# Centred tokens accumulated under the mixed heads in PSUM, and a plain mean of the mixed tokens

### Which function is being tuned?

```python
x = x + xattn(layernorm(x), ctx, ctx, Wq, bq, Wk, bk, Wv, bv, Wo, bo)   # 16 heads, 2048 context rows
x = x + attn(layernorm(x), W_Q, W_K, W_V)
x = x + ffn(layernorm(x), W_r, W_k, W_v, mu_r, mu_k)

def attn(x, W_Q, W_K, W_V):          # per token: the 16 heads are mixed with each other
    Q, K, V = ((x @ W.T).reshape(B, L, 16, 32) for W in (W_Q, W_K, W_V))
    sK = softmax(swapaxes(K, -1, -2), axis=-1)          # over the 16 heads
    tran_V = einsum('bldh,blhe->blde', sK, V)
    return einsum('blhd,blde->blhe', softmax(Q, axis=-1), tran_V).reshape(B, L, d)

def ffn(x, W_r, W_k, W_v, mu_r, mu_k):
    x_prev = shift_right_by_one_token(x)
    r = sigmoid((mu_r * x + (1 - mu_r) * x_prev) @ W_r.T)
    k = (mu_k * x + (1 - mu_k) * x_prev) @ W_k.T
    return r * (square(relu(k)) @ W_v.T)

def layernorm(x): return (x - mean(x)) / sqrt(var(x) + 1e-5)
```

### Which lines change?

The three bf16 parts of `cen` are put into banks 5 and 6 by products with the identity, each token's columns repeated for the four quadrants of partitions, and the head products are accumulated on top of them (start=False). The banks then hold centred tokens plus mixed heads. Each quadrant is copied out of them once, by VectorE (two) and ScalarE (two, and the last token), into `x2`, where VectorE added before. The mean of the third layer norm is a product of `x2` with the averaging matrix and a reduction; the sums, the masked sums and `share` are gone. The residual is completed later by adding the first block's mean back. The two fillers between the transposes and the head by head products are gone, and the four ahead of the transposes have become two. The last token's products stand behind the second group's. The value bias of the cross attention's second half is added at the last feature tile and not at the first. `shares` of the key mix is done in two halves. Declarations of tiles and semaphores are left out here.

```diff
@@ -462,19 +457,19 @@
                 if h == 0 and kt % 2 == 0:
                     pe.wait_ge(S["u_act"] if kt == 0 else S["u_dve"], 1)
                 banks = ((4, 6), (4, 5))[h]
-                if h and kt == 0:
+                if h and kt == KT - 1:
                     pe.wait_ge(S["acc_scaled"], 1)
                     for i in range(MPH):
                         m = h * MPH + i
                         pe.matmul(ps[:, banks[i], 0:GC], bv_rows[:, m * P:m * P + P], acc[h][:, 0, i * GC:(i + 1) * GC],
-                                  start=True, stop=False)
+                                  start=False, stop=False)
                 for i in range(MPH):
                     if h:
 
                         pe.wait_ge(S["u_dve"], kt + 2 + (i if kt == KT - 1 else 0))
                     m = h * MPH + i
                     last = pe.matmul(ps[:, banks[i], 0:GC], w_sb["wv"][:, kt, m * P:m * P + P], u_sb[:, h, kt, i * GC:(i + 1) * GC],
-                                     start=h == 0 and kt == 0, stop=kt == KT - 1)
+                                     start=kt == 0, stop=kt == KT - 1)
                 if kt == KT - 1:
                     last.then_inc(S["o_mm"], 1)
 
@@ -585,7 +580,6 @@
             variances(1, 1)
             pe.wait_ge(part_set["w_q"], 4)
             pe.wait_ge(last_set["w_q"], 2)
-            pe.wait_ge(S["x1_set"], 2)
             project_parts(2, "w_q", cen_parts).then_inc(S["proj_q"], 1)
 
             pe.wait_ge(S["km_set"], 1)
@@ -600,7 +594,15 @@
             pe.matmul(ps[:, 7, 0:KT * TQ], const[:, C_GROUP, :], ek[:, :, :].rearrange("p m t -> p (m t)"),
                       start=True, stop=True).then_inc(S["ksum_mm"], 1)
             project(4, w_sb["w_v"], cen, range(2, KT)).then_inc(S["proj_v"], 1)
-            stay_busy(4, 6)
+            pe.wait_ge(S["k_top"], 1)
+            same = upper(const[:, C_ID:C_ID + 1, :])[:, 0, :]
+            for part in range(PARTS):
+                under = upper(cen_parts[:, part, :, 0:NG * TG]).rearrange("p m t -> p t m").unsqueeze(2)
+                pe.matmul(ps[:, 5, :], same, under.to_broadcast([P, NG * TG, HPT, KT]), start=part == 0, stop=False)
+            stay_busy(2, 6)
+            for part in range(PARTS):
+                under = upper(cen_parts[:, part, :, TQ - 1:TQ]).rearrange("p m t -> p t m")
+                pe.matmul(ps[:, 6, 0:H], same, under.to_broadcast([P, HPT, KT]), start=part == 0, stop=False)
 
             pe.wait_ge(S["v_rows_t"], HPT)
             v_flat = v_t[0:HD, :, :, :].rearrange("p t j m -> p (t j m)")
@@ -610,8 +612,6 @@
                 n = P if g < NG else H
                 last = pe.transpose(ps[0:n, 1, g * HD:(g + 1) * HD], v_flat[:, g * P:g * P + n], const[0:HD, C_ID, 0:HD])
             last.then_inc(S["vt_mm"], 1)
-            stay_busy(2, 0)
-
             pe.wait_ge(S["rows_zero"], 2)
             pe.wait_ge(S["k_rows"], HPT)
             pe.wait_ge(S["q_rows"], HPT)
@@ -620,24 +620,25 @@
                                  q_flat[:, g * GW:(g + 1) * GW], start=True, stop=True)
                 if g % 2:
                     last.then_inc(S["g_mm"], 1)
-            pe.matmul(ps[0:H, 4, 0:H], k_flat[:, NG * P:NG * P + H], q_flat[:, NG * GW:NG * GW + H],
-                      start=True, stop=True).then_inc(S["g_mm"], 1)
+                if g == 1:
+                    pe.matmul(ps[0:H, 4, 0:H], k_flat[:, NG * P:NG * P + H], q_flat[:, NG * GW:NG * GW + H],
+                              start=True, stop=True).then_inc(S["g_last_mm"], 1)
 
             pe.wait_ge(S["v_copied"], 2)
             for g in range(NG):
                 if g % 2 == 0:
                     pe.wait_ge(S["g_set"], g // 2 + 1)
                 last = pe.matmul(ps[:, 5, g * P:(g + 1) * P], v_rows[:, g, :, :].rearrange("p j e -> p (j e)"), g_m[:, g, :],
-                                 start=True, stop=True)
+                                 start=False, stop=g == NG - 1)
+                if g == 1:
+                    pe.wait_ge(S["g_last_set"], 1)
+                    pe.matmul(ps[:, 6, 0:H], v_rows[0:H, NG, :, :].rearrange("p j e -> p (j e)"), g_last[0:H, 0:H],
+                              start=False, stop=True).then_inc(S["h_last_mm"], 1)
             last.then_inc(S["h_mm"], 1)
-            pe.wait_ge(S["g_last_set"], 1)
-            pe.matmul(ps[:, 6, 0:H], v_rows[0:H, NG, :, :].rearrange("p j e -> p (j e)"), g_last[0:H, 0:H],
-                      start=True, stop=True).then_inc(S["h_mm"], 1)
-
-            pe.wait_ge(S["share_set"], 2)
-            pe.matmul(ps[:, 0, 0:TQ - 1], avg[:, :], share[:, 0:TQ - 1], start=True, stop=True)
-            pe.matmul(ps[:, 0, TQ - 1:TQ], avg[0:H, :], share[0:H, TQ - 1:TQ], start=True, stop=True).then_inc(S["h_mean"], 1)
-
+
+            pe.wait_ge(S["x2_set"], HPT // 2)
+            pe.wait_ge(S["x2_act"], HPT + HPT // 2)
+            feature_means(0, x2[:, :, :]).then_inc(S["mean_mm"], 1)
 
             stay_busy(5, 7)
             pe.wait_ge(in_w["f_k"], 16)
@@ -645,6 +646,7 @@
             pe.wait_ge(S["mix_k"], 1)
             project(2, w_sb["f_k"], xmix[:, 0, :, :], range(1), range(KT // 2))
             variances(2, 1)
+            pe.wait_ge(S["mix_k"], 2)
             project(2, w_sb["f_k"], xmix[:, 0, :, :], range(1), range(KT // 2, KT))
             project(2, w_sb["f_k"], xmix[:, 0, :, :], range(1, KT)).then_inc(S["k_mm"], 1)
             pe.wait_ge(last_set["f_r"], 2)
@@ -817,13 +819,18 @@
                            .to_broadcast([P, NG, HPT, HD]), ACT.Copy).then_inc(S["v_copied"], 1)
             act.activation(v_rows[0:H, NG, :, :], ps[0:H, 1, NG * HD:(NG + 1) * HD].unsqueeze(1)
                            .to_broadcast([H, HPT, HD]), ACT.Copy).then_inc(S["v_copied"], 1)
-            act.wait_ge(S["g_mm"], NG // 2 + 1)
+            act.wait_ge(S["g_last_mm"], 1)
             act.activation(g_last[0:H, :], ps[0:H, 4, 0:H], ACT.Copy).then_inc(S["g_last_set"], 1)
 
-            act.wait_ge(S["h_mm"], 2)
+            act.wait_ge(S["h_last_mm"], 1)
             for j in range(HPT):
-                act.activation(o_last[HD * j:HD * (j + 1), :, 0], ps[HD * j:HD * (j + 1), 6, j * KT:(j + 1) * KT],
-                               ACT.Copy).then_inc(S["o_last_set"], 1)
+                o = slice(HD * j, HD * (j + 1))
+                act.activation(x2[o, :, TQ - 1], ps[o, 6, j * KT:(j + 1) * KT], ACT.Copy).then_inc(S["x2_act"], 1)
+            act.wait_ge(S["h_mm"], 1)
+            for j in range(HPT // 2, HPT):
+                o = slice(HD * j, HD * (j + 1))
+                act.activation(x2[o, :, 0:NG * TG], ps[o, 5, :].rearrange("p (t j m) -> p j m t", j=HPT, m=KT)[:, j, :, :],
+                               ACT.Copy).then_inc(S["x2_act"], 1)
             load_table(ACT.Sqrt)
             deviation(2)
             load_table(ACT.Sigmoid)
@@ -1104,6 +1111,7 @@
                 dve.tensor_copy(a_t[o, MPH:KT, 0:TQ], ps[o, 4:6, j * TQ:(j + 1) * TQ]).then_inc(S["a_set"], 1)
 
             dve.wait_ge(S["y_mean_mm"], 1)
+            dve.tensor_tensor(std[:, 0, :], std[:, 0, :], ps[:, 0, 0:TQ], ALU.add).then_inc(S["mean1_set"], 1)
             link(dve.tensor_tensor(res_cen[:, :, :], res_cen[:, :, :], tiles_over(ps[:, 0, 0:TQ], KT), ALU.subtract))
             halves = [slice(h * KT // 2, (h + 1) * KT // 2) for h in range(2)]
             for h, o in enumerate(halves):
@@ -1112,8 +1120,6 @@
                 dve.wait_ge(S["cen_set"], 2 + h)
                 split(cen_parts[:, :, o, :]).then_inc(S["cen_split"], 1)
             dve.tensor_tensor(sq[:, :, :], cen[:, :, 0:TQ], cen[:, :, 0:TQ], ALU.mult).then_inc(S["sq_set"], 1)
-            for h, o in enumerate(halves):
-                dve.tensor_tensor(x1[:, o, :], res[:, o, :], tokens((7, 2)[h])[:, o, :], ALU.add).then_inc(S["x1_set"], 1)
             value_last(1)
             value_last(2)
 
@@ -1164,41 +1170,15 @@
                 mask = const[:, C_MASK, :].rearrange("p (t h) -> p t h", h=H).unsqueeze(1).to_broadcast([P, 2, TG, H])
                 dve.tensor_tensor(g_m[:, 2 * i:2 * i + 2, :].rearrange("p g (t h) -> p g t h", h=H), own, mask,
                                   ALU.mult).then_inc(S["g_set"], 1)
-            dve.wait_ge(S["v_copied"], 1)
-            v_sums = mark(dve.tensor_reduce(v_sum[:, 0:NG], v_rows[:, 0:NG, 0, :], AX_X, ALU.add))
-            dve.wait_ge(S["v_copied"], 2)
-            v_last = mark(dve.tensor_reduce(v_sum[0:H, NG:NG + 1], v_rows[0:H, NG, 0, :], AX_X, ALU.add))
-            dve.wait_ge(S["g_set"], NG // 2)
-            g_cols = mark(dve.tensor_reduce(g_col[:, 0:NG], g_m[:, :, :], AX_X, ALU.add))
-            dve.wait_ge(S["g_last_set"], 1)
-            g_last_col = mark(dve.tensor_reduce(g_col[0:H, NG:NG + 1], g_last[0:H, 0:H], AX_X, ALU.add))
-            dve.wait_ge(S["dve_chain"], v_sums)
-            in_token = mark(dve.tensor_tensor(v_mask[:, :, :], tiles_over(const[:, C_MASK, 0:P:H], NG), over(v_sum[:, 0:NG], TG), ALU.mult))
```

(55 more changed lines are left out.)

### What did one profiled run look like?

How to read it: one execution, slowest core, us unless ns; L and a number is a source line. 1 busy time by engine, 2 the same in 40 slices (tenths; PEclk the granted TensorE clock), 3 DMA queues, 4 the chain that set the end, 5 groups by cost and what they waited for, 6 DMA issues and landing times.

```text
span 153.6 us, 3140 instructions; the slowest of 8 cores (152.6 to 153.6 us)
## 1 busy us (share of the span) xinstructions
PE 144.9 (94%) x1293; PEld 140.4 (91%) x1294; DVE 118.0 (77%) x216; ACT 83.9 (55%) x147; POOL 12.9 (8%) x34
## 2 busy tenths in 40 slices
PE   7999899998999999999999999999999899988990
PEld 7998799998998999999999999999999799865990
DVE  0435643769879999879399998999979759759982
ACT  3266655669578478761655683517563434645400
POOL 5200000000000000020000001148000100300000
PEclk9999999999999999999999999999999999999999
DMA  7799999996000000019999700362718000000000
GB/s 98 246 313 316 350 321 330 346 318 245 0 4 0 2 0 0 4 19 262 259 294 348 256 4 0 60 213 30 241 23 256 0 6 0 4 0 0 0 4 18
DMA packets 4333, 19.93 MB, mean 130 GB/s; under 512 B 864, under 2 KB 992, under 8 KB 2400
## 3 DMA queue, kind: packets, MB, share of 16 engines
q1 hardware_dynamic: 4176, 19.73, 41.8%
q10 hardware_dynamic: 144, 0.01, 0.1%
HBM read 19.68 MB, written 0.07 MB: 129 GB/s over the span
## 4 chain that ended last, share of the span: by engine, by line
PE 81%; DVE 10%; ACT 5%; issue 2%; POOL 0%; DVEq 0%; POOLq 0%
PE ps L434 10%; PE ps L440 10%; PE ps L435 9%; PE ps L400 9%; PE ps L404 9%; PE ps L396 8%; PE ps L303 4%; PE ps L323 4%; PE ps L476 2%; PE ps L513 2%; PE ps L522 2%; PE ps L372 2%; DVE cr_lo L909 2%; DVE ct_lo L903 2%; PE ps L347 1%
## 5 line engine op out<-in xcount | busy, mean ns | idle before, releaser
L434 PE MATMUL ps<-p_hi,cr_hi 128*128 128x264 f32 x120 | 30.9, 289 | 0.0
L435 PE MATMUL ps<-p_hi,cr_lo 128*128 128x264 f32 x120 | 30.4, 284 | 0.0
L435 PEld LDWEIGHTS ps<-p_hi,cr_lo 128*128 128x128 f32 x120 | 22.6, 189 | 0.0
L434 PEld LDWEIGHTS ps<-p_hi,cr_hi 128*128 128x128 f32 x120 | 22.6, 188 | 0.0
L396 PE MATMUL ps<-qp_hi,ct_hi 128*128 128x264 f32 x128 | 21.7, 290 | 0.4 <-ACT qp_hi L686 0.3
L400 PE MATMUL ps<-qp_hi,ct_lo 128*128 128x264 f32 x128 | 21.1, 286 | 0.9 <-DVE ct_lo L903 0.9
L404 PE MATMUL ps<-qp_lo,ct_hi 128*128 128x264 f32 x128 | 20.8, 284 | 0.0
L692 ACT ACTIVATE sc<-ps 128x264 f32<-128x264 f32 x32 | 12.5, 391 | 14.4 <-PE ps L404 13.8
L440 PE MATMUL ps<-p_lo,cr_hi 128*128 128x264 f32 x120 | 19.5, 284 | 0.0
L400 PEld LDWEIGHTS ps<-qp_hi,ct_lo 128*128 128x128 f32 x128 | 17.6, 188 | 1.4 <-DVE ct_lo L903 1.4
L396 PEld LDWEIGHTS ps<-qp_hi,ct_hi 128*128 128x128 f32 x128 | 17.7, 188 | 1.0 <-issue 0.8
(11 more groups left out here) (203 smaller groups left out, 241.7 us busy)
## 6 DMA issues: line engine op xcount, KB each, us to landing
cr_raw<-in_ctx_r SPq DMA_DIRECT2D x4, 1024.0 KB, 24.4
ct_raw<-in_ctx_t SPq DMA_DIRECT2D x3, 1024.0 KB, 14.9
wq_sb<-in_wq SPq DMA_DIRECT2D x4, 256.0 KB, 6.5
wkt_sb<-in_wkt SPq DMA_DIRECT2D x2, 512.0 KB, 9.5
w_q_sb<-in_w_q SPq DMA_DIRECT2D x1, 1024.0 KB, 6.3
w_k_sb<-in_w_k SPq DMA_DIRECT2D x1, 1024.0 KB, 9.9
wv_sb<-in_wv SPq DMA_DIRECT2D x1, 1024.0 KB, 14.0
wo_sb<-in_wo SPq DMA_DIRECT2D x1, 1024.0 KB, 15.9
```

The costliest lines, as they stand in the source:

```text
L434: pe.matmul(o, cr_hi[:, t, d], hi, start=t == 0, stop=False)
L435: pe.matmul(o, cr_lo[:, t, d], hi, start=False, stop=False)
```

### What were the times without the change?

| | before |
|---|---|
| device time, median of 3 (range) | 155.87 us (155.22 to 156.13) |
| the profiled execution | 155.35 us; its span in the profile 153.6 us |
| spans of the 8 cores | 152.6 to 153.6 us |
| granted TensorE clock, by core | 0.996 to 1.0 of full speed |
| busy, share of the span | TensorE 94%, VectorE 77%, ScalarE 55%, GpSimd 8% |
| chain of waits, share by engine | TensorE 81%, VectorE 10%, ScalarE 5% |

### Faster or slower?

The edit cost 2.8% of the run time.

| | before | after |
|---|---|---|
| device time, median (compared runs) | 155.59 us (155.22 to 156.13) | 160.04 us (159.90 to 160.17) |
| ratio, with its 95% interval | 1 | 1.028 (1.024 to 1.032) |
| span of the profiled run, slowest core | 153.6 us | 158.0 us |
| spans of the other cores | 152.6 to 153.4 us | 154.0 to 155.3 us on six, 158.0 us on a seventh |
| lowest mean granted clock of a core in that run | 0.996 | 0.968 |

What follows compares the result with a forecast made beforehand. TensorE was taken as busy almost throughout but not setting the pace alone, the last 16 us being one chain across TensorE, VectorE and ScalarE. 155.87 - 0.75 - 0.1 = 155.0 us, between 154.2 and 155.9.

Steps and rivals of the forecast that it cites:

- at the fillers' 0.22 to 0.27 us each it uses that up and delays the transposes by 0.1 to 0.2 us: Ahead of the transposes: identity products replacing two fillers use up TensorE's 0.39 us of slack; transposes 0.1 to 0.2 us later.
- the strongest way to slower: Identity products, columns 384 bytes apart, run at quarter rate: 1.5 to 2 us before transposes, 156.7 us; slower had chance 0.08.
- the forecast gain of 0.85 us: Whole kernel: 0.75 us and 0.1 us taken off 155.87 us, giving 155.0 us.
- Without them up to 0.5 us is saved: Ahead of the k by q products: the two fillers are on the chain, and removing them saves up to 0.5 us.
- 0.7 us earlier in all: From masks to the mean's subtraction: it ends near 140.75 instead of 141.47, 0.7 us earlier.
- The gain of 0.3 us at the start: Before the first head product: the v_rows copies, now needed there together with its mask, give about 0.3 us.
- 32 products of f_k: After the mean's subtraction: VectorE's shares and the 32 products of f_k follow as before.
- halving the shares of the key mix: After the subtraction: shares in halves win nothing, since the variance product follows at once.
- at most 0.1 us: Last block: adds at 147.91 leave VectorE's queue, but the last value product ends at 149.78; at most 0.1 us follows.

### Why was the prediction wrong?

**The main cause.** The three products that put the centred tokens into PSUM (with the identity) read their columns 384 bytes apart and took 0.86 us each instead of 0.22 us; TensorE's granted clock then fell to half, and because the two fillers behind the transposes were gone too, it stayed there for 10 us on at least one core. With the reading order alone turned, the kernel took 155.94 us instead of 160.04 us. The kernel before took 157.48 us with the slow products in place of two of its fillers, and 159.28 us when its two fillers behind the transposes were taken out as well, with the long fall on one core in three of four runs. With these two fillers put back into the changed kernel it took 158.32 us.

**The step that failed: "at the fillers' 0.22 to 0.27 us each it uses that up and delays the transposes by 0.1 to 0.2 us."** This is said of the identity products ahead of the transposes, against 0.39 us for which TensorE waited there. The transposes came 1.78 us late. The price of a product was taken from fillers with the same column count, and the column count was the wrong measure: appended to the kernel before, 512 columns took 0.22 to 0.23 us contiguous or 4 bytes apart, 0.44 us at 8 bytes, and 0.85 to 0.91 us at 16, 32, 64 and 384. The prediction named exactly this as the strongest way to slower, a quarter of the rate and 1.5 to 2 us, and the size of that was right. But it gave no reason for leaving it out of the likely case: the fillers it took the price from read contiguous columns, and it showed no row of a product that steps as the new ones do.

**The time of that way to slower, 156.7 us, was short as well.** It started from the forecast gain of 0.85 us, which did not come, and it had no term for the clock. The slow products by themselves took the kernel before to 157.48 us, the change took 160.04 us. A core with the long fall lost 3.8 us to one without it between the k by q products and the first value product of the last block, and the slowest core is the metric.

**"Without them up to 0.5 us is saved" (the two fillers behind the transposes): right in itself, wrong in its place.** The distance from transposes to k by q products shrank from 0.84 to 0.39 us. (The prediction has the k by q products of the kernel before wait until 137.09, the modelled end of the fillers; they began at 136.94, so 0.45 us was to be had.) But behind the slow products the fillers also kept the fall of the clock short: put back into the changed kernel they took it from 160.04 to 158.32 us, and the half clock from 10.1 to about 3.4 us.

**"0.7 us earlier in all" from the heads and the mean: wrong.** The terms behind it run from the end of the masks of the kernel before (138.45) over head products (0.6 us) and copies (to 139.6) to the end of the mean's subtraction at 140.75, in place of 141.47. The gain of 0.3 us at the start is not in them, although it says "in all", and 32 products of f_k are 16, each shown as two records. From the first k by q product to the end of the subtraction it took 4.53 us before (141.47 - 136.94) and 4.97 us after at full clock (143.66 - 138.69), where these terms give 3.8 us. Most of the miss of 1.16 us lies ahead of the copies: 0.45 us in the masks, which the prediction left where they were, and 0.40 us in the head products behind them. The timeline of the changed kernel on core 6 (first k by q product at 138.69) shows it:

```profile
139.44 0.42 DVE L1171 TENSOR_TENSOR g_m<-ps,const 128x256 f32<-128x256 f32 x1 [2.82 <-PE ps L619]
...
140.23 0.42 DVE L1171 TENSOR_TENSOR g_m<-ps,const 128x256 f32<-128x256 f32 x1 [0.36 <-PE ps L619]
...
140.62 0.39 PE L635 MATMUL ps<-g_last,v_rows 16*128 16x16 f32 x2
...
140.94 0.71 PE L631 MATMUL ps<-g_m,v_rows 128*128 128x128 f32 x4
...
141.05 0.75 ACT L828 ACTIVATE x<-ps 32x4 f32<-32x4 f32 x4 [1.29 <-PE ps L635]
141.69 0.59 DVE L1177 COPY x<-ps 32x128 f32<-32x128 f32 x2 [1.04 <-PE ps L631]
141.82 0.56 ACT L832 ACTIVATE x<-ps 32x128 f32<-32x128 f32 x2
```

The last token's products stand between the groups, so the second mask waited 0.36 us, and the masks ended 1.96 us after the first k by q product (140.65 - 138.69), against 1.51 us before. The head products ended 1.00 us after the masks (141.65 - 140.65), where 0.6 us had been forecast and 0.83 us was measured before, and the copies 0.73 us after that, against about 0.55 us. From there the mean went nearly as forecast: 1.28 us from the last copy to the end of the subtraction, against 1.15. ScalarE's row of small copies ends at 141.80 and leaves no room: with the fast reading order and the last token's products put behind all groups again, the masks ended 0.35 us and the head products 0.5 us sooner, but ScalarE's copies 0.4 us later, and the kernel took 157.10 us instead of 155.94 us. So the order between the groups costs what is missing at the masks, and ScalarE's queue is the reason that it can't simply be undone. Even with the fast reading order, at 155.94 us, the change as a whole is level with the kernel before or a little slower (ratio 1.0018).

**What held.** That halving the shares of the key mix wins nothing held within 0.13 us: from the subtraction's start to the first f_k product 0.91 us before and 0.78 us after. From the first value product of the last block to the end of the last addition it took 3.12 us before and 3.05 us after, within the "at most 0.1 us" that was forecast for the adds moved out of VectorE's queue.

### What carries over to other kernels?

Price a matmul by how its columns lie, and not by how many there are: take a row whose moving operand and whose output step as the new one's do, and where none exists, time one beside a contiguous product before building on it. Products that do nothing are not free to remove: here, behind slowly read products, they were worth more (1.7 us) than they cost (0.45 us). Read the granted clock for every core and not only for the slowest of one trace, since a fall that hits one core in eight sets the time of all.

### What did the runs show of the hardware?

- TensorE at half clock took no longer for slowly read products. In the kernel with the reading orders appended, three products with 384 bytes between columns took 169.00 - 166.38 = 2.62 us on core 1 at a granted clock of 0.50, and 168.79 - 166.20 = 2.59 us on core 7 at 1.00. Contiguous fillers at 0.50 took 0.42 us each ((169.83 - 169.00) / 2), against 0.22 us at 1.00. So it is the reading that limits the slow ones, and not the array. The rows of core 1:

```profile
166.38 2.80 PE L686 MATMUL ps<-cen_parts,w_q_parts 128*128 128x512 bf16 x3
169.00 1.03 PE L309 MATMUL ps<-w_q_parts 128*128 128x512 bf16 x2
169.83 2.76 PE L689 MATMUL ps<-cen_parts,w_q_parts 128*128 128x512 bf16 x3
```

- Through the slow products of the change TensorE is shown as busy for 3.20 of 3.20 us, and the clock fell all the same 0.7 to 1.4 us after their end, with TensorE still busy. In the kernel with the reading orders appended it fell on core 1 at 165.3, within the products with 64 bytes between columns, with TensorE busy for 15.70 of the 15.70 us from 149.5 to 165.2. The fall isn't certain on a given core: behind the slow products of the change only one to five cores of a run had it.
- A fall came in two lengths, about 3.4 us and about 10 us, and in the kernel before with slow products and without the fillers behind the transposes both stood in one run (core 5 and core 0). What decides between them on a given core, beyond that the long one came only where these fillers were missing, stays open.
- In the kernel with the fast reading order and the last token's products behind all groups, the clock fell for some 3.4 us on three of eight cores while TensorE waited 1.5 us for ScalarE's copies or just behind that wait. With those products between the groups, where this wait is about 0.9 us, no core of ten runs had a mean clock below 0.992.
